# The rows of the q and k stacks interleaved over partitions 0 to 95

### What is the reference?

```python
def attention(query, key, value, Wq, bq, Wk, bk, Wv, bv, Wo, bo):
    q, k, v = proj(query, Wq, bq), proj(key, Wk, bk), proj(value, Wv, bv)
    q = q * cos + _rotate_half(q) * sin
    k = k * cos + _rotate_half(k) * sin
    scores = jnp.einsum('bhqd,bhkd->bhqk', q, k) / np.sqrt(D_K)
    scores = jnp.where(dist <= WINDOW, scores, -1e9)
    out = jnp.einsum('bhqk,bhkd->bhqd', softmax(scores), v)
    return out.transpose(0, 2, 1, 3).reshape(B, S, D_MODEL) @ Wo.T + bo

x = x + jnp.tanh(g_xattn[0]) * attention(_layernorm(x), ctx_1024, ctx_1024, ...)
x = x + jnp.tanh(g_ffn[0]) * ffn(_layernorm(x), w_gate, w_up, w_down)   # with rounding of activations and weights
```

### Which lines change?

The three transfers of a stack write every second partition. The first group (48 rows) goes to partitions 0, 2, ... 94, the second (32 rows) to 33, 35, ... 95, the third (16 rows) to 1, 3, ... 31. Before, they lay in partitions 0 to 47, 48 to 79 and 80 to 95. Source, sizes and order of the transfers are the same, for q and for k.

```diff
+GROUP_ROWS = ((0, 6 * DK), (2 * DK + 1, 6 * DK), (1, 2 * DK))
...
-                row = 0
-                for g in range(3):
-                    rows = (3 - g) * DK
-                    sp.dma_start(stack[row:row + rows, :, :].rearrange("r s t -> r (s t)"), scratch[n + "_rows"](b.buf, g)).then_inc(stack_loaded[n][b.buf], 16)
-                    row += rows
+                for g, (first, end) in enumerate(GROUP_ROWS):
+                    sp.dma_start(stack[first:end:2, :, :].rearrange("r s t -> r (s t)"), scratch[n + "_rows"](b.buf, g))\
+                        .then_inc(stack_loaded[n][b.buf], 16)
```

### Where does the old version spend its time?

How to read it: one execution, slowest core, us unless ns; L and a number is a source line. 1 busy time by engine, 2 the same in 40 slices (tenths; PEclk the granted TensorE clock), 3 DMA queues, 4 the chain that set the end, 5 groups by cost and what they waited for, 6 DMA issues and landing times. The chain is left out here.

```text
span 1367.1 us, 27802 instructions
## 1 busy us (share of the span) xinstructions
PE 1203.8 (88%) x8963; PEld 786.5 (58%) x8995; DVE 1212.9 (89%) x3603; ACT 826.5 (60%) x1336; POOL 549.5 (40%) x1357
## 2 busy tenths in 40 slices
PE   5689898989998988998988659998999799968998
PEld 3457666666666666666666434443433334427887
DVE  3799999999999999999998849997999989988886
ACT  2255656666666665656565536665677599983332
POOL 1177777777777777777776610000000000000000
PEclk9699999999999999999999869999999999988999
DMA  2757575757565666666664202223455455546764
GB/s 78 156 121 183 135 174 139 168 139 164 143 161 146 158 151 153 154 151 158 146 161 112 102 8 93 111 97 127 158 183 185 159 191 196 199 165 205 241 225 169
DMA packets 132369, 207.27 MB, mean 152 GB/s; under 512 B 11159, under 2 KB 97050, under 8 KB 126106
## 3 DMA queue, kind: packets, MB, share of 16 engines
q1 hardware_dynamic: 132250, 205.86, 54.4%
HBM read 125.60 MB, written 79.69 MB: 150 GB/s over the span
## 5 line engine op out<-in xcount | busy, mean ns | idle before, releaser
L670 DVE CUSTOM_DVE_ANT_0 psum<-psum,band 128x178 f32<-128x178 f32 x1024 | 316.5, 372 | 38.4 <-PE psum L878 38.1
L552 ACT ACTIVATE probs<-psum 128x356 f32<-128x356 f32 x512 | 210.6, 468 | 162.7 <-PE psum L895 162.2
L486 POOL TENSOR_SCALAR_AFFINE_SELECT probs<-probs 128x154 f32<-128x154 f32 (+1 forms) x512 | 221.4, 443 | 156.5 <-ACT probs L552 150.5
L1088 PE MATMUL psum<-xnT,w_upT 128*128 (+1 forms) x1152 | 261.1, 384 | 19.0 <-DVE maxima L1312 8.8
L1088 PEld LDWEIGHTS psum<-xnT,w_upT 128*128 128x128 f16 x1152 | 109.9, 99 | 170.0 <-issue 32.6
L878 PE MATMUL psum<-k_stack,q_stack 96*128 96x178 bf16 x1024 | 141.3, 245 | 51.3 <-DVE smax L670 47.4
L495 POOL TENSOR_SCALAR_AFFINE_SELECT probs<-probs 128x254 f32<-128x254 f32 (+1 forms) x512 | 180.3, 375 | 0.0
L895 PE MATMUL psum<-q_stack,k_stack 98*128 98x178 bf16 x1024 | 136.2, 242 | 16.8 <-DMA q_stack<-shiftT 10.5
L670 DVE DVE_READ_ACCUMULATOR2_ANT smax<- 128x1 f32 x1024 | 142.9, 140 | 0.0
L1688 PE MATMUL psum<-w_downT,xnT 128*128 128x256 f16 x1152 | 128.3, 275 | 16.0 <-DVE xnT L1638 16.0
L878 PEld LDWEIGHTS psum<-k_stack,q_stack 96*128 96x128 bf16 x1024 | 74.2, 98 | 109.0 <-DVE smax L670 87.2
(11 more groups left out here) (189 smaller groups left out, 2265.3 us busy)
## 6 DMA issues: line engine op xcount, KB each, us to landing
k_parts_scratch<-k_parts SPq DMA_DIRECT2D x32, 384.0 KB, 2.5
q_parts_scratch<-q_parts SPq DMA_DIRECT2D x32, 384.0 KB, 2.6
k_stack<-k_parts_scratch SPq DMA_DIRECT2D x32, 384.0 KB, 5.1
q_stack<-q_parts_scratch SPq DMA_DIRECT2D x32, 384.0 KB, 7.3
gate_scratch<-g_stage SPq DMA_DIRECT2D x16, 768.0 KB, 3.2
g_in<-gate_scratch SPq DMA_DIRECT2D x16, 768.0 KB, 4.6
sig_scratch<-w_gateT SPq DMA_DIRECT2D x32, 384.0 KB, 2.3
sig_again<-sig_scratch SPq DMA_DIRECT2D x32, 384.0 KB, 3.4
```

What stands on the lines that cost most here:

```text
L486: nc.gpsimd.affine_select(out=t[:, :, 0:n], in_=t[:, :, 0:n], pattern=[[0, 2], [1, n]], compare_op=ALU.is_ge, fill=0.0, base=WINDOW - off, ...
L552: nc.scalar.activation(ring_tile(probs, b, pair, c)[:].rearrange("p e j -> p (e j)"), scoreT_bank[c][:, 0:2 * SPAN], ACT.Exp, scale=DK ** ...
L670: ins = nc.vector.tensor_tensor_reduce(out=mine, in0=mine, in1=keep["band"][:, t, :], scale=1.0, scalar=-3e38, op0=ALU.add, op1=ALU.max, a ...
L1088: last = nc.tensor.matmul(bank[:], weights[wp][:, c * I + f * P:c * I + (f + 1) * P], x_parts[:, c, bass.ds(j * (2 * TILE) + xp * TILE, TI ...
```

### How fast was the old version?

| | before |
|---|---|
| median of 3 runs | 1368.02 us |
| profiled execution, its own time | 1368.83 us |
| its span | 1367.1 us |
| mean granted TensorE clock | 0.965 |
| PE busy | 1203.8 us (88%) |
| DVE busy | 1212.9 us (89%) |
| ACT busy | 826.5 us (60%) |
| POOL busy | 549.5 us (40%) |
| DMA queue q1, share of 16 engines | 54.4% |

### What happened to the run time?

The edit hardly moved the run time (-0.43%).

| | before | after |
|---|---|---|
| median | 1368.02 us (1367.55 to 1373.15, 5 runs) | 1362.93 us (1361.47 to 1365.09, 5 runs) |
| span of the profiled execution | 1367.1 us | 1362.2 us |
| mean granted TensorE clock | 0.965 | 0.967 |
| DMA queue q1, share of 16 engines | 54.4% | 47.9% |

The ratio after to before is 0.9957, with a 95% interval of 0.9939 to 0.9976: the change makes the kernel 0.43% faster (0.24% to 0.61%). That is 5.1 us by the medians and 5.9 us (3.3 to 8.3) by the ratio, which isn't formed from the medians.

A forecast was written before the change was run, and what follows sets the result against it. VectorE was taken to pace the steady batches, one every 22.48 us. The start gives 1.75 us if loads are about 2 us faster, else 0, plus 0 to 2 us behind; likeliest -2 us, 1366.0 us, range 1362.5 to 1369.5.

The forecast's parts named there:

- the sum for the two ends of the attention: Whole gain: 1.75 us at the start if loads are about 2 us faster, else 0, plus 0 to 2 us behind it.
- all waits for the shift rows: Some ten TensorE waits for the small shift-row load queued behind the stack loads: worth 0 to 2 us in all.
- the steady part gives nothing: Steady batches: VectorE paces them, one every 22.48 us, and its wait of about 1 us comes back regardless of late loads.
- the cap on the first batch: First batch: q loads faster by 2 us or more give back at most VectorE's 1.75 us wait for the first score matmul.
- The slow side: Strided destination slows loads: shift rows 1 us later in 32 batches, half reaching VectorE, +16 us, 1384 us; chance of slower 0.10.

### Why was the prediction right in its range and wrong in its size?

The prediction was 1366.0 us, 2 us less, as the likeliest, with 1362.5 to 1369.5 us as the range. Measured were 1362.93 us: inside the range, but the gain of 5.1 us is two and a half times the one forecast. The step that failed is the sum for the two ends of the attention: at most 1.75 us for the first batch, and the drain inside 0 to 2 us for all waits for the shift rows, with 2 us as the likeliest in all. Interleaving the first and the last batch alone gave 5.1 us (3.1 to 7.0), more than the 3.75 us that both terms allow together, though the interval reaches below that.

**The main cause.** The six loads of a batch into the q and k stacks finish sooner when their rows are interleaved over partitions 0 to 95: the last load of q lands 5.6 us after its issue, not 8.3 us. That counts in two of 32 batches. With only the first and the last batch interleaved the kernel was at 0.9963 of the kernel before (0.9949 to 0.9977), against 0.9957 (0.9939 to 0.9976) for the full change; with only the thirty between interleaved it was at 1.0002 (0.9993 to 1.0012).

**Right: the steady part gives nothing.** It was said that VectorE paces the batches and that TensorE's short waits for the shift rows, which queue behind the stack loads, are mostly absorbed. A batch takes 22.48 us before and after; with batches 1 to 30 alone interleaved, TensorE had no such wait left from 100 to 735 us (before: nine, 5.4 us), and the kernel took 1368.83 us beside 1368.53 us.

**Too small: the cap on the first batch.** At most 1.75 us was put down for the start, since in the profiled execution of before VectorE waited only 1.75 us for the first score matmul. With the first batch alone interleaved the kernel took 1364.64 us, 2.7 us less by the ratio (1.0 to 4.5); that interval still holds 1.75 us. The traces say more. From the issue of the q loads to the matmul it was 9.39, 9.86 and 10.05 us in three kernels with the first batch contiguous, and 6.71, 6.30 and 6.85 us in three with it interleaved. VectorE's wait of about 1 us for a score matmul, which comes once in each steady batch, serves as a mark. From the same issue to the first such mark, after the fill and at the same step of VectorE's work in each kernel, it was 66.59, 66.19 and 66.94 us in the three contiguous ones and 64.56, 64.05 and 63.98 us in the interleaved ones: the fill became 1.6 to 3.0 us shorter, 2.4 us on average.

The wait of 1.75 us was a poor measure of this. TensorE projects q right before; in the profiled execution of before the projection ran at a granted clock of 0.50 (1.2 GHz) and took 3.78 us, so VectorE's rotary work on q ended late, just ahead of the matmul. With the first batch contiguous but the projection at a granted clock of 1.00 (2.4 GHz, 1.99 us), VectorE waited 4.60 us for that matmul. But neither wait is what came back. With the first and the last batch interleaved and the projection again at 3.78 us, VectorE began the first scores 1.88 us sooner after the issue, about the 1.75 us of the cap, and yet the mark after the fill came 2.61 us sooner. With all batches interleaved and the projection at 1.99 us it began them 3.29 us sooner than in that contiguous kernel with 1.99 us (7.06 after 10.35 us), and the mark came 1.63 us sooner (64.56 after 66.19 us). So the clock explains the length of the wait and not the gain; what the rest of the fill adds or takes back was not followed further.

**Wrong: the late waits were put in one sum with the steady ones.** All waits for the shift rows together were given 0 to 2 us. Two of them, 3.55 and 1.49 us, stand at 743.67 and 768.72 us, where the pipeline drains: the projections that fill TensorE's time in the steady part are gone, and it comes to the shift rows early. The second was hardly changed (1.20 us after). Interleaving batch 31 alone brought the first of these matmuls from 28.7 to 29.1 us after the last of the steady marks down to 26.9 us, and the kernel to 0.9988 of before (0.9977 to 1.0), 1.6 us (0 to 3.1). That this part reaches the end rests on the pair too: first and last together gave 5.1 us (3.1 to 7.0) where the first alone gave 2.7 us (1.0 to 4.5). How the gain divides between fill and drain is known only that roughly, and the traces don't show the drain's part arriving. Counted from the last steady mark, the first matmul of the feed-forward part came after 94.55 to 98.95 us in four executions with batch 31 contiguous and after 94.75 to 97.85 us in four with it interleaved. TensorE's clock covers it there: in the two with only the last, or the first and the last, batch interleaved the second of the last three output projections began 1.8 us sooner than before (54.03 and 54.06 us after the mark, not 55.82 us), and then took 3.31 and 3.57 us at a granted clock of 0.57 and 0.53, not 1.89 us at 1.00.

**Why the loads are faster.** The prediction left this open. The share of the 16 DMA engines that the kernel's transfers take fell from 54.4% to 47.9% at the same packets and bytes, and it follows the placement in steps: 51.6% with the groups contiguous but in reversed order (48 rows in the upper partitions 48 to 95), 49.1% with a step of two but the second group in partitions 0 to 62 and the third in 64 to 94, 47.9% with the first two groups on both sides of partition 64. So the step alone is not the cause; what orders all four is how widely and evenly the rows of one transfer spread. The Trainium skill (SBUF — State Buffer, "Door 1: The DMA port swizzle") maps partitions to 16 ports by bits 2 to 4 and 6 of their number; by that map, as I count it, the most rows of one of the three transfers at one port are 8, 4, 4 before, then 4, 4, 4, then 4, 4, 2, and 4, 2, 2 after. By the same map the three transfers reach 8, 8 and 4 ports before, then 12, 8, 4, then 16, 8, 8, and 16, 16, 8 after; the second group reached both halves of the ports already before (partitions 48 to 63 and 64 to 79), which the prediction counts as new. The trace agrees with either count in the order of the four kernels, so the runs don't tell them apart; it doesn't show a port, so that this map is the mechanism is consistent with the runs and not shown by them. A smaller share was not enough for a gain in time: at 51.6% the kernel took 0.9999 of before (0.9989 to 1.0009), at 49.1% 0.9965 (0.995 to 0.9981).

**The slow side** (a strided destination makes the loads slower, 1384 us) did not come: the first group of q lands after 4.9 us instead of 7.3 us.

### What carries over to other kernels?

When a transfer fills only some of the partitions, as the 96 rows here, and the order of the rows is free (the contracted rows of a matmul are, if both operands are permuted alike), try spreading its rows over the lower and the upper half; it cost no instruction here. Don't expect the saved transfer time back in a steady pipeline that another engine paces: thirty of 32 batches gave nothing. Read the fill and the drain by themselves. And don't take one wait of one profiled execution as the cap of a gain: the same wait was 1.75 us in one and 4.60 us in another, with TensorE at its slower or faster level just before, and the fill became shorter by about 2.4 us. Count from a fixed event, such as the issue of the load, to a mark behind the fill, in several executions.

### What did the runs show of the hardware?

- The same 205.86 MB in the same 132250 packets took 54.4%, 51.6%, 49.1% or 47.9% of the DMA engines, by nothing but the partitions that the 96 stack rows go to.
- A 4 KB transfer is held back by large ones ahead of it in the queue. In the drain the shift rows were issued at 736.75 us, and TensorE began the matmul that needs them at 743.67 us, 6.92 us later; with the loads ahead of them faster, 3.82 us later (735.02 to 738.84).
- TensorE's clock in the fill differs from one execution to the next: the same eight matmuls of the projection of q took 3.78 us in three of the profiled executions and 1.99 us in five. TensorE had been idle ahead of the projection of k before it for 3.53, 3.53 and 3.61 us in the three, and for 3.55 us in one and 4.27 to 4.31 us in four of the five; what decides the level between 3.53 and 3.61 us is open.
- The start of the fill differs too, ahead of anything that was changed: the q loads of the first batch were issued at 40.42 and 40.57 us in two executions with it contiguous and at 39.53 and 39.03 us in two others, and the mark after the fill stood at 107.01 and 106.99 us in the former and at 105.72 and 105.97 us in the latter, some 1.2 us that have nothing to do with the change.
